# An attention block rewritten with two-part operands, and with another order of work where one batch passes into the next

## The edit

Tokens, queries, position queries, position keys, query maps and gate weights are held as a main part (F32R) and a rest part, and each f32 product of them becomes three F32R products (`three`; in `scores` six and the mask). GpSimd makes the rests of the position queries and keys, VectorE those of the tokens and the content queries. The residual no longer goes through transposed raw tokens and a centring product: the output weights have their row mean taken off, GpSimd subtracts the mean from the tokens, and 16 products of 128 columns per batch add both parts of them into the output bank. GpSimd squares the tokens; VectorE's sums of them move from block 3 to block 6, where a second sum is added. The variance and the scaling of a batch's second half move into the first two blocks of the next batch, and the biases of the hidden layer from the setup into the first batch. Loads are ordered anew. `normalise` is unchanged.

```diff
+                def centred_tokens(b):
+                    pool.wait_ge(mean_r, FIRST + 1 + b)
+                    pool.wait_ge(res_mm, FIRST + b * NC)
+                    nc.gpsimd.tensor_tensor(xc[:], xin[:], xmn[:, 1, :].unsqueeze(2).to_broadcast([P, NT, D]),
+                                            ALU.subtract).then_inc(xcf_r, 1)
+                    pool.wait_ge(xcf_r, FIRST + 1 + b)
+                    nc.gpsimd.tensor_copy(xc_main[:], xc[:]).then_inc(xcm_r, 1)
+                    pool.wait_ge(xcm_r, FIRST + 1 + b)
+                    nc.gpsimd.tensor_tensor(xc_rest[:], xc[:], xc_main[:].bitcast(F32),
+                                            ALU.subtract).then_inc(xc_r, 1)
+
+                def rest_of_positions(k, b):
+                    s = PIECES[k]
+                    pool.wait_ge(qbm_r, FIRST + k + 1 + b * 3)
+                    nc.gpsimd.tensor_tensor(QB_rest[:, s], m1[:, s], QB_main[:, s].bitcast(F32),
+                                            ALU.subtract).then_inc(qbr_r, 1)
...
                 token_scale(0)
-                pool.wait_ge(s_load2, 16 * len(later_loads))
-                pool.wait_ge(s_c1, 1)
-                prepare(0)
-                for b in range(0, B - 1):
-                    batch(b, True)
+                first_weights()
+                rest_of_positions(0, 0)
+                rest_of_positions(1, 0)
+                centred_outputs()
+                rest_of_positions(2, 0)
+                centred_tokens(0)
+                tables(0)
+                squares(1)
+                token_scale(1)
+                rstd(0, 0)
+                rest_of_positions(0, 1)
+                rest_of_positions(1, 1)
+                rstd(1, 0)
+                rest_of_positions(2, 1)
+                centred_tokens(1)
...
                 def mean_square(b):
-                    dve.wait_ge(x_in, 16 + b * 16)
-                    nc.vector.tensor_tensor(xsq[:], xin[:], xin[:], ALU.mult).then_inc(xsq_d, 1)
-                    dve.wait_ge(xsq_d, FIRST + 1 + b * 2)
-                    nc.vector.tensor_reduce(xms[:, 0, :], xsq[:], AX.X, ALU.add).then_inc(xsq_d, 1)
-                    dve.wait_ge(xsq_d, FIRST + 2 + b * 2)
+                    dve.wait_ge(xsq_d, FIRST + 1 + b)
+                    nc.vector.tensor_reduce(xms[:, 0, :], xsq, AX.X, ALU.add).then_inc(own_sum, 1)
+                    dve.wait_ge(own_sum, FIRST + 1 + b * 2)
                     nc.vector.tensor_scalar(xms[:, 1, :], xms[:, 0, :], 1.0 / D, 1e-6, ALU.mult, ALU.add).then_inc(ms_r, 1)
+
+                def mean(b):
+                    nc.vector.tensor_reduce(xmn[:, 0, :], xin[:], AX.X, ALU.add).then_inc(own_sum, 1)
+                    dve.wait_ge(own_sum, FIRST + 2 + b * 2)
+                    nc.vector.tensor_scalar(xmn[:, 1, :], xmn[:, 0, :], 1.0 / D, None, ALU.mult).then_inc(mean_r, 1)
...
+                def heads(b):
+                    rotate(0, b)
+                    rotate(1, b)
+                    position_queries(0, b)
+                    rest_of_content(b)
+                    position_queries(1, b)
+                    rowmax(0, b)
...
                 def batch(b, fill=None):
                     for i in range(NT):
                         normalise(i, b)
                         if i + 1 < NT:
                             rowmax(i + 1, b)
...
+                        if b and i == 0:
+                            tail(1, 6, b - 1)
+                        if b and i == 1:
+                            tail(1, 7, b - 1)
                         if i == NT - 1 and fill:
                             fill(-4, 0)
-                        for k in SLOT.get(i, ()):
-                            tail(0, k, b)
-                        if i == 3 and not fill:
+                        if i in (2, 3):
+                            tail(0, 2 * i - 4, b)
+                        if i == 5:
+                            tail(0, 1, b)
+                            tail(0, 3, b)
+                        if i == 6 and not fill:
                             mean_square(b + 1)
+                            mean(b + 1)
...
+                def three(out, w_main, w_rest, x_main, x_rest, first=True, last=True):
+
+                    nc.tensor.matmul(out, w_main, x_main, start=first, stop=False)
+                    nc.tensor.matmul(out, w_rest, x_main, start=False, stop=False)
+                    return nc.tensor.matmul(out, w_main, x_rest, start=False, stop=last)
...
                     if k == 4:
-                        pe.wait_ge(gt_r, FIRST + (2 * c + 2) + b * 4)
-                        for m in range(VC):
-                            last = nc.tensor.matmul(bank, woa[:, m, :], gated[:, m, :], start=(m == 0), stop=(m == VC - 1))
-                        last.then_inc(res_mm, 1)
-                    if k == 5:
-                        pe.wait_ge(y_r, n + 1)
-                        nc.tensor.matmul(bank, centre[:], yT[:], start=True, stop=True).then_inc(cen_mm, 1)
+                        pe.wait_ge(xc_r, FIRST + 1 + b)
+                        pe.wait_ge(gt_r, FIRST + (3 if c else 2) + b * 4)
+                        nc.tensor.matmul(bank, woa[:, 0, :], gsb[:, 0, :], start=True, stop=False)
+                        for part in (xc_main, xc_rest):
+                            for s in range(TC):
+                                nc.tensor.matmul(bank[:, s * P:(s + 1) * P], part[:, c * TC + s, :], identr[:],
+                                                 start=False, stop=False)
+                        if c == 1:
+                            pe.wait_ge(gt_r, FIRST + 4 + b * 4)
+                        nc.tensor.matmul(bank, woa[:, 1, :], gsb[:, 1, :], start=False, stop=True).then_inc(res_mm, 1)
                     if k == 6:
...
                 def scores(i, b):
-                    if i >= 1:
+                    if i >= 2:
                         pe.wait_ge(exp_r, FIRST + (i - 1) + b * NT)
...
                     for c in range((i + TC) // TC):
                         n = min(CH, P * (i + 1) - c * CH)
-                        o = ps[:, 2 * (i % 2) + c, 0:n]
-                        nc.tensor.matmul(o, QA[:, qs], XT[:, c * CH:c * CH + n], start=True, stop=False)
+                        o, cs = ps[:, 2 * (i % 2) + c, 0:n], slice(c * CH, c * CH + n)
+                        nc.tensor.matmul(o, QA_main[:, qs], XT_main[:, cs], start=True, stop=False)
+                        nc.tensor.matmul(o, QA_main[:, qs], XT_rest[:, cs], start=False, stop=False)
                         diag = c == i // TC
-                        last = nc.tensor.matmul(o, QB[:, qs], KEYF[:, c * CH:c * CH + n], start=False, stop=not diag)
                         if diag:
-                            last = nc.tensor.matmul(o[:, n - P:n], identb[:], causalb[:], start=False, stop=True)
+                            nc.tensor.matmul(o[:, n - P:n], identb[:], causalb[:], start=False, stop=False)
+                        if c == 0 and i == 0:
+                            pe.wait_ge(qar_r, FIRST + 1 + b * NC)
+                        nc.tensor.matmul(o, QA_rest[:, qs], XT_main[:, cs], start=False, stop=False)
+                        if c == 0 and i in (0, 1, TC):
+                            piece = (0, 1, TC).index(i)
+                            pe.wait_ge(qbm_r, FIRST + piece + 1 + b * 3)
+                            pe.wait_ge(qbr_r, FIRST + piece + 1 + b * 3)
+                        nc.tensor.matmul(o, QB_main[:, qs], KEY_main[:, cs], start=False, stop=False)
+                        nc.tensor.matmul(o, QB_main[:, qs], KEY_rest[:, cs], start=False, stop=False)
+                        last = nc.tensor.matmul(o, QB_rest[:, qs], KEY_main[:, cs], start=False, stop=True)
                     last.then_inc(s_mm, 1)
 
...
                 def queries(w, bank, done, b):
                     for c in range(NC):
-                        last = nc.tensor.matmul(ps[:, bank + c, :], bmat[:, w, :], XT[:, c * CH:(c + 1) * CH],
-                                                start=True, stop=True)
+                        cs = slice(c * CH, (c + 1) * CH)
+                        pe.wait_ge(xt_r, FIRST + c + 1 + b * NC)
+                        nc.tensor.matmul(ps[:, bank + c, :], bmat_main[:, w, :], XT_main[:, cs], start=True, stop=False)
+                        nc.tensor.matmul(ps[:, bank + c, :], bmat_rest[:, w, :], XT_main[:, cs], start=False, stop=False)
+                    for c in range(NC):
+                        cs = slice(c * CH, (c + 1) * CH)
+                        pe.wait_ge(xtr_r, FIRST + c + 1 + b * NC)
+                        last = nc.tensor.matmul(ps[:, bank + c, :], bmat_main[:, w, :], XT_rest[:, cs], start=False, stop=True)
                     last.then_inc(done, 1)
...
+                def heads(b):
+                    pe.wait_ge(pt_ev, FIRST + b * NQ)
+                    queries(1, 4, p1_mm, b)
+                    queries(2, 0, p2_mm, b)
+                    pe.wait_ge(exp_r, FIRST + b * NT)
```

(196 more changed lines are left out.)

346 lines of the change are left out of this document (187 added, 159 removed).

## The computation

```python
x_tilde = x * jax.lax.rsqrt(jnp.mean(jnp.square(x), axis=-1, keepdims=True) + 1e-06)
x_tilde = x_tilde * g_ln
q = x_tilde @ W_q / tau
k = x_tilde @ W_k
v = x_tilde @ W_v
xl_r = sinusoid_embs(T, D) @ W_r
scores_ac = jnp.einsum('bik,bjk->bij', q + xl_u, k)
scores_bd = rel_shift(jnp.einsum('bik,jk->bij', q + xl_v, xl_r))
scores = scores_ac + scores_bd
keep = jnp.tril(jnp.ones((T, T), dtype=bool))
scores = scores - 1e30 * jnp.logical_not(keep)
w = jax.nn.softmax(scores, axis=-1)
wv = jnp.einsum('bij,bjv->biv', w, v)
wv = wv * jax.nn.silu(x_tilde @ W_g)
res = wv @ W_o
# then: x = _layernorm(x + res); x = _layernorm(x + ffn(x))
```

## Where the time went without the edit

| | before |
|---|---|
| time, median of 3 (lowest to highest) | 994.9 us (993.26 to 997.66) |
| time of the profiled execution, its span | 1000.35 us, 998.6 us |
| granted TensorE clock, mean over the span | 0.969 of full speed |
| TensorE matmul busy in the span | 891.7 us (89%) |
| VectorE, ScalarE, GpSimd busy | 693.3, 609.0, 502.9 us |
| chain that ended last | TensorE 75%, VectorE 13%, ScalarE 4%, GpSimd 2% |

### Its profile

The page is one execution under the profiler, slowest core; times in us unless marked ns, Lnnn a source line. Parts: engine busy times, 40 slices in busy tenths (PEclk is TensorE's granted clock), DMA queues, the critical chain, the costliest instruction groups (busy, mean ns, idle before and its releaser), DMA issues.

```text
span 998.6 us, 21362 instructions
## 1 busy us (share of the span) xinstructions
PE 891.7 (89%) x8423; PEld 682.1 (68%) x8423; DVE 693.3 (69%) x1080; ACT 609.0 (61%) x1328; POOL 502.9 (50%) x266
## 2 busy tenths in 40 slices
PE   3898898989789999999987997899999999879772
PEld 2555565646578888888865775788888888756551
DVE  2653535354799999999953447999999999435775
ACT  0233333334377888888865773888888888657550
POOL 0500000132477767767731556777677676315663
PEclk9799999999999999999998999999999999989996
DMA  8100001000011222111110000111221211100001
GB/s 260 54 8 5 18 1 43 1 0 1 22 34 44 45 47 45 41 44 35 34 34 1 22 1 22 33 45 44 52 45 37 45 34 34 33 1 1 22 22 42
DMA packets 29054, 33.77 MB, mean 34 GB/s; under 512 B 6514, under 2 KB 17692, under 8 KB 28700
## 3 DMA queue, kind: packets, MB, share of 16 engines
q1 hardware_dynamic: 26636, 29.51, 12.3%
q10 hardware_dynamic: 2320, 2.88, 0.8%
HBM read 9.05 MB, written 2.10 MB: 11 GB/s over the span
## 4 chain that ended last, share of the span: by engine, by line
PE 75%; DVE 13%; ACT 4%; issue 4%; POOL 2%; DMA 1%; SPq 0%; POOLq 0%; ACTq 0%; DVEq 0%
PE ps L1161 7%; PE ps L1281 6%; PE ps L1248 6%; PE ps L1185 5%; PE ps L1228 5%; PE ps L1152 5%; PE ps L1153 4%; PE ps L1154 4%; PE ps L1212 3%; PE ps L1507 3%; PE ps L649 3%; PE ps L1503 2%; PE ps L1504 2%; PE ps L661 2%; PE ps L625 2%
## 5 line engine op out<-in xcount | busy, mean ns | idle before, releaser
L988 POOL TENSOR_TENSOR qkr<-rc,rs 128x1024 f32<-128x1024 f32 x64 | 152.3, 2380 | 117.8 <-DVE qkn L1106 116.1
L990 POOL TENSOR_TENSOR rn<-ss,mhalf 128x16 f32<-128x16 f32 x64 | 186.4, 2913 | 28.4 <-DVE ss L1128 27.6
L1015 ACT ACTIVATE prb<-ps,nmx 128x128 f32<-128x128 f32 x512 | 138.9, 391 | 1.0 <-DVE nmx L1077 1.0
L1007 ACT ACTIVATE pT<-ps 128x512 f32<-128x512 f32 x128 | 77.8, 608 | 68.7 <-PE ps L1161 68.7
L1092 DVE TENSOR_TENSOR rc<-ps,tcos 128x1024 f32<-128x1024 f32 x64 | 78.3, 1224 | 27.8 <-PE ps L1154 27.6
L1152 PE MATMUL ps<-wqkv_main,hT_rest 128*128 128x512 f32 x192 | 89.2, 465 | 3.6 <-ACT sq L1047 3.6
L1077 DVE TENSOR_REDUCE nmx<-ps 128x4 f32<-128x512 f32 x128 | 82.2, 684 | 11.5 <-PE ps L1185 11.5
L1106 DVE TENSOR_TENSOR qkn<-qkr,rn 128x1024 f32<-128x1024 f32 x64 | 85.6, 1338 | 5.3 <-POOL rn L990 5.1
L1161 PE MATMUL ps<-ident,prb 128*128 128x128 f32 x512 | 84.4, 288 | 2.4 <-ACT oT L1029 1.4
L364 ACT ACTIVATE prob<-ps,nmax 128x128 f32<-128x128 f32 (+7 forms) x32 | 23.7, 742 | 96.5 <-DVE nmax L459 96.5
L1098 DVE TENSOR_TENSOR rs<-ps,tsin 128x512 f32<-128x512 f32 x128 | 81.8, 681 | 0.0
(11 more groups left out here) (165 smaller groups left out, 2161.2 us busy)
## 6 DMA issues: line engine op xcount, KB each, us to landing
VA<-VB SPq DMA_DIRECT2D x128, 130.0 KB, 2.3
hT<-XS SPq DMA_DIRECT2D x32, 128.0 KB, 2.3
out<-VB SPq DMA_DIRECT2D x8, 256.0 KB, 2.3
XS<-in_L_ffn_wqkv SPq DMA_DIRECT2D x2, 768.0 KB, 4.1
xin<-in_L_attn_x SPq DMA_DIRECT2D x3, 512.0 KB, 4.1
rel_q<-in_c_rel ACTq DMA_DIRECT2D x1, 1024.0 KB, 7.7
XS<-in_c_rot SPq DMA_DIRECT2D x1, 1024.0 KB
w<-in_L_ffn_w SPq DMA_DIRECT2D x2, 341.0 KB
```

What stands on the lines that cost most here:

```text
L988: nc.gpsimd.tensor_tensor(qkr[:], rc[:], rs[:], ALU.add).then_inc(add_r, 1)
L990: nc.gpsimd.tensor_tensor(rn16[:, j % 2, :], ss16[:, j % 2, :], mhalf[:], ALU.pow).then_inc(rn_r, 1)
L1015: last = nc.scalar.activation(prb[:, j % 2, k, :], ps[:, BS + f, h * P:(h + 1) * P], ACT.Exp, bias=nmx[:, k:k + 1])
```

## Measured

Faster: a run takes 2.9% less time than it did.

The changed kernel takes 967.34 us (median of 4 runs, 966.54 to 971.91) against 996.28 us before: a ratio of 0.971, 95% interval 0.9651 to 0.9769, some 29 us faster.

What follows compares the result with a forecast made beforehand. TensorE was taken to bound the first 260 us, with short serial waits on other engines in each batch. 994.9 - 14 (matmuls) - 15 (waits) - 5 (setup) + 4 (contention) gave about 965 us, range 943 to 985 us.

Steps and rivals of the forecast that it cites:

- Matmul form: In scores, queries and gate, three F32R passes replace each f32 product, saving 0.14 us or a little more; 14 us over four batches.
- Waits: Inverse root to scaling at batch borders and sums of squares in block 3 leave the path: 15 us over three batches.
- Setup: Bias products and splitting ahead of the first normalisation go: 7 us, of which perhaps 2 us return in the first batch.
- Contention: GpSimd now works in every batch, adding 1 us to some blocks of the two quiet batches: 4 us in all.
- The feared way to the other side: GpSimd's longer list holds up VectorE in all blocks: 67 us over 32 normalisations, about 1032 us; slower by over 0.5%: 0.06.

## Review

### Why the prediction was right, and which terms were off

The forecast was 965 us, with 943 to 985 us as its range; the kernel takes 967.34 us. The main cause is that the batches became shorter in the two ways that the forecast named. TensorE has less work of its own, above all through the cheaper form of the products. And it waits less for VectorE, ScalarE and GpSimd at the passage from one batch to the next (the batch border) and in block 3, as steps of theirs were moved away from there. From the first-half scaling of the first batch to that of the last the time fell from 173.9 to 147.5 us, by 26.4 us: TensorE's busy time by 17.4 us and its idle time by 9.0 us (from 16.6 to 7.6 us). With f32 products, the variance and scaling between the batches and stand-in sums in block 3 all put back into one kernel, this stretch takes 176.1 us, and the kernel is within 0.5% of the one before (999.78 us, ratio 0.9954, 0.9919 to 0.9989).

Which of the two ways is the larger is not settled. Put back alone, the products cost 7.5 us of the stretch, the border's steps 16.5 us and the sums 9.8 us. But the prices of the last two hold losses that the kernel before did not have; in the joint kernel, too, TensorE ran at half clock for some 17 us behind the borders, up to 8.5 us of its time.

**Matmul form: right as TensorE's time, too large on the path.** The forecast gave 14 us to the three F32R passes, 3.5 us in each of four batches. A pass of 512 columns did take 0.23 us, three of them 0.69 us against 0.86 us. With one f32 product in the place of three, TensorE's busy time from batch to batch grew by 3.8, 3.8 and 3.5 us, as forecast. The time itself grew by 2.5, 3.3 and 1.7 us, as a part of the longer products falls into waits, and the whole kernel took 976.01 us. The narrowest scores did not gain: at 128 columns three passes take about 0.33 us, the f32 product 0.22 us.

**Waits: right in kind, but not priced by their length.** The forecast gave 2.5 us for each border and 2.5 us for the sums in block 3, 15 us in three batches together. Pricing a wait by its length is the step that was off. In the kernel before, TensorE stood still for 2.0 to 2.2 us in block 3; behind that the granted clock fell to 0.50 for some 3.4 us in the first two batches, up to 1.7 us more in each, and stayed at 1.00 in the third. Put back, the waits cost still more. With the variance and scaling between the batches the kernel took 984.15 us, 5.2 to 5.9 us per border; with 2.4 us of stand-in sums in block 3 it took 980.44 us, and one batch paid 6.3 us. In both the clock fell behind the wait (a mean of 0.69 and 0.66 over the next 10 to 11 us). These prices belong to the edits and the new order: the border put back lacks the query products that covered ScalarE's copies, so TensorE waits 1.2 us for them at each, and the clock falls at borders where the kernel before kept 1.00. In the dearest block 3 the normalisation, too, took 1.87 us beside GpSimd instead of 0.56 us. The prices overlap: alone the three edits cost 8.3, 18.3 and 12.2 us up to the last batch's first-half scaling, together 34.3 us and not 38.8 us.

**Setup: the net was right.** The forecast was 5 us; the first transpose of probabilities comes 5.4 us earlier, at 34.23 us. It missed what happens on the way: the bias products moved into the first batch wait 6.24 us for the last of the loads that SyncE issues one after another.

**Contention: about right.** The forecast added 4 us for normalisations slowed by GpSimd. Summed over all shapes they take 28.6 us after and 23.9 us before, 4.7 us more. TensorE waits for them for 4.7 us in all, and 4.3 us of that stand behind six normalisations of 1.5 to 3.2 us. That this wait is smaller than the 11.2 us before has another reason: the sums no longer stand ahead of the normalisation in block 3. The feared way to the other side, GpSimd holding up all 32 of them, did not come: a normalisation of 1024 columns takes 754 ns as before.

**Not foreseen: the last batch.** An inverse root was moved in GpSimd's queue behind the fill of the next layer, and TensorE waits 7.0 us for it. With the order swapped back it waits 1.64 us, but the whole time of 965.65 us can't be told from the changed kernel's. That the total came out within 3 us is luck in part. At the last batch's first-half scaling the changed kernel leads by 35.3 us, where the forecast's terms up to there give some 28 us (an estimate: 5 for the setup, 12 for the products, 15 for the waits, less 4 for contention). The wait in the last batch then costs some 5 us, and the medians lie only 29 us apart where the two profiled executions lie 33.4 us apart. The half clock of the kernel before behind block 3 is up to 3.4 us of the 7 us beyond the forecast; no run says where the rest comes from.

### What to carry to other kernels

Where one engine is busy for nine tenths of a stage, list its waits as well as its cycles: here 9.0 of 26.4 us came out of the tenth in which TensorE stood still. Price a gap by what the clock does behind it as well as by its length, and look at the granted clock of the stretch after it. A step that is put back to learn its price can cost more than it did before: compare the trace with that of the kernel before, and not only the time. When a step is moved in the list of an in-order engine, read what stands ahead of it there; one inverse root of 1.01 us behind two steps of another stage became a wait of 7 us.

### What was not expected of the hardware

A wait of 1.18 us of TensorE was followed by a granted clock with a mean of 0.69 over 11 us, with matmuls at nearly double duration, while the kernel before kept 1.00 over 23 us around a border with waits of about 1 us. Within the kernel before, TensorE stood still for 2.04 us behind block 3's sums in batch 1 and again in batch 2, with the same work on either side. These are 4 us soon after each of the two waits, with the granted clock as the last figure but two:

```profile
117.00:121.00 4.00, 4.00 (x16) 2.91 (x14) 1.28 (x3) 2.24 (x5) 0.69 (x1) 0.57 0.00 0
175.70:179.70 4.00, 4.00 (x20) 2.52 (x19) 1.19 (x3) 2.13 (x5) 0.60 (x1) 1.00 0.00 0
```

The step with the slow stretch took 58.61 us from batch to batch, the other 56.95 us. What decides between the two stays open.

GpSimd's inverse root also slowed beside VectorE: 1.92 us in the timeline of the kernel after from 69.11 us, while VectorE scaled tokens, against 1.01 us in the last batch. VectorE's scaling of tokens took 1.22 us then, the mean of the kernel before:

```profile
68.95 1.22 DVE L596 TENSOR_TENSOR xn<-xin,xrs 128x1024 f32<-128x1024 f32 x1
69.11 1.92 POOL L347 TENSOR_TENSOR yrs<-yvar,mhalf 128x4 f32<-128x4 f32 x1 [3.22 <-DVE yvar L563]
```
